# One Silu in place of Identity, Tanh and a product in a transformer layer's feed-forward, with new orders on all engines

## What was changed

The activation is one ScalarE pass with the function Silu, read from PSUM with the bias `b1`, written to the ring `hT`. The buffer `half_z`, VectorE's product step `hidden` and the scaled copy of `b1` are gone. The ring has six places. The orders of all five queues are new; of them the lines are shown that are spoken of later.

```diff
 SYNC_ORDER = """
-    adj.0:0 wo.0:1 xT.1:0 wo.0:2 rows.0:0 heads.0:0-1 ident.0:0 xT.2:0 wo.0:0 w1.0:2 w2.0:1 w1.0:1 heads.1:0-1 w1.0:0
-    adj.1:0 x1.0:0 ctx.0:0-1 xT.3:0 w2.0:2 w2.0:0 rows.0:1 ctx.0:2-3 x_gamma2.0:0 adj.2:0 heads.2:0-1 ctx.1:0-1 x1.1:0
...
+    adj.0:0 xT.1:0 wo.0:1 rows.0:0 heads.0:0-1 ident.0:0 wo.0:2 xT.2:0 w1.0:2 wo.0:0 w1.0:1 x1.0:0 adj.1:0 heads.1:0-1
+    w2.0:0 xT.3:0 ctx.0:0-1 w1.0:0 w2.0:2 ctx.0:2-3 w2.0:1 rows.0:1 ctx.1:0-1 heads.2:0-1 adj.2:0 x1.1:0 heads.3:0
...
 TENSOR_ORDER = """
-    v.0:0-1@0,1 qk.1:0@2 scores.0:0-1@3,4,5,6 qk.1:1-5@7,0,2,3,4 probsT.0:0@7,0 qk.2:0-3@2,3,1,5 context.0:0@4
-    scores.1:0@7,6 qk.2:4@0 probsT.0:1@4,2 v.1:0-1@3,1 qk.2:5@5 v.2:0-1@7,6 context.0:1@0 probsT.1:0@2,5
-    attention_out.0:0@4 scores.1:1@3,1 context.1:0@2 qk.3:0-2@5,0,3 attention_out.0:1@1 qk.3:3-5@5,0,3 probsT.1:1@4,1
-    scores.2:0-1@5,0,2,3 context.1:1@4 x1T.0:0-1@1,5 attention_out.1:0@0 up.0:0-11@1,5,7,6,1,5,7,4,6,1,5,2
...
+    v.0:0-1@6,7 qk.1:0@0 scores.0:0-1@1,2,3,4 qk.1:1-5@5,6,7,0,1 probsT.0:0@2,5 qk.2:0-3@6,7,0,1 context.0:0@2
+    scores.1:0@3,4 probsT.0:1@5,6 qk.2:4@7 v.1:0@2 qk.2:5@0 v.1:1@6 attention_out.0:0@3 context.0:1@4 scores.1:1@1,5
+    probsT.1:0@7,2 v.2:0-1@0,4 attention_out.0:1@7 context.1:0@1 qk.3:0-5@5,6,2,3,1,7 probsT.1:1@5,6 x1T.0:0@2
+    scores.2:0-1@3,1,7,5 context.1:1@6 x1T.0:1@2 attention_out.1:0@3 up.0:0-7@2,1,0,6,4,2,1,0 attention_out.1:1@6
...
 SCALAR_ORDER = """
-    qk.0:0-5 qk.1:0 w_hi.0:1-2 exp.0:0-3 qk.1:1-4 w_hi.0:5 qk.1:5 probsT.0:0 exp.0:4-7 ctxT_hi.0:0 w_hi.0:4 qk.2:0-3
-    w_hi.0:3 qk.2:4 exp.1:0-2 qk.2:5 exp.1:3 probsT.0:1 probsT.1:0 ctxT_hi.0:1 w_hi.0:6 w_hi.0:8 exp.1:4-6 qk.3:0-2
-    ctxT_hi.1:0 exp.1:7 squares1.0:0-1 qk.3:3-5 probsT.1:1 x1T_hi.0:0-1 exp.2:0-3 ctxT_hi.1:1 silu.0:0-6 exp.2:4-5
-    silu.0:7-8 exp.2:6-7 squares1.1:0-1 silu.0:9-10 ctxT_hi.2:0 silu.0:11 exp.3:0 x1T_hi.1:0-1 exp.3:1-3 silu.1:0-1
...
+    qk.0:0-5 qk.1:0 w_hi.0:2 w_hi.0:1 exp.0:0-3 qk.1:1-5 probsT.0:0 w_hi.0:5 exp.0:4-7 ctxT_hi.0:0 qk.2:0-2 w_hi.0:4
+    w_hi.0:6 qk.2:3 probsT.0:1 exp.1:0-3 qk.2:4 ctxT_hi.0:1 qk.2:5 probsT.1:0 w_hi.0:3 exp.1:4-5 w_hi.0:8 ctxT_hi.1:0
+    exp.1:6 squares1.0:0 exp.1:7 squares1.0:1 qk.3:0-5 probsT.1:1 x1T_hi.0:0-1 exp.2:0-1 ctxT_hi.1:1 exp.2:2-3
+    silu.0:0-3 squares1.1:0 silu.0:4-6 squares1.1:1 silu.0:7-11 exp.2:4 ctxT_hi.2:0 x1T_hi.1:0 exp.2:5 x1T_hi.1:1
+    exp.2:6-7 squares2.0:0-1 silu.1:0-1 ctxT_hi.2:1 silu.1:2 exp.3:0-3 silu.1:3-11 squares1.2:0-1
+    x1T_hi.2:0-1 ctxT_hi.3:0 squares2.1:0 exp.3:4-7 silu.2:0-2 squares2.1:1 silu.2:3-7 ctxT_hi.3:1 silu.2:8-11
+    squares1.3:0-1 x1T_hi.3:0-1 silu.3:0-2 squares2.2:0 silu.3:3-6 squares2.2:1 silu.3:7-11 table.3:0 last_hi.3:1 squares2.3:0
...
 GPSIMD_ORDER = """
-    w_lo.0:1 w_lo.0:0 add_bo.0:0 w_lo.0:7 rstd1.0:0-1 x1_b2.0:0-1 add_gamma2.0:0 add_bo.1:0 hidden_lo.0:0-7
...
+    w_lo.0:0-1 add_bo.0:0 rstd1.0:0-1 w_lo.0:7 x1_b2.0:0-1 hidden_lo.0:0 add_bo.1:0 hidden_lo.0:1-3 rstd1.1:0-1
...
-    RING = 3
+    RING = 6
...
-            def silu_parts(g, f):
+            def silu(g, f):
 
                 act.wait_ge(up_done.sem, up_done.at(g, f + 1))
...
                 nc.scalar.activation(
-                    half_z[:, f % RING, :], bank("up", g, f)[:, 0:NT], ACT.Identity, bias=cols_scaled[:, KD + f : KD + f + 1], scale=0.5
-                ).then_inc(half_z_done.sem, 1)
-                act.wait_ge(half_z_done.sem, half_z_done.at(g, f + 1))
-                nc.scalar.activation(hT[:, f % RING, :], half_z[:, f % RING, :], ACT.Tanh).then_inc(tanh_done.sem, 1)
+                    hT[:, f % RING, :], bank("up", g, f)[:, 0:NT], ACT.Silu, bias=col("b1", f)
+                ).then_inc(hT_done.sem, 1)
...
-            def hidden(g, f):
-
-                dve.wait_ge(tanh_done.sem, tanh_done.at(g, f + 1))
-                nc.vector.scalar_tensor_tensor(
-                    hT[:, f % RING, :], hT[:, f % RING, :], 1.0, half_z[:, f % RING, :], ALU.add, ALU.mult
-                ).then_inc(hT_done.sem, 1)
```

More of the change, by code:

```diff
@@ L34 @@
 SYNC_ORDER = """
-    adj.0:0 wo.0:1 xT.1:0 wo.0:2 rows.0:0 heads.0:0-1 ident.0:0 xT.2:0 wo.0:0 w1.0:2 w2.0:1 w1.0:1 heads.1:0-1 w1.0:0
-    adj.1:0 x1.0:0 ctx.0:0-1 xT.3:0 w2.0:2 w2.0:0 rows.0:1 ctx.0:2-3 x_gamma2.0:0 adj.2:0 heads.2:0-1 ctx.1:0-1 x1.1:0
-    heads.3:0-1 cross.2:0 ctx.1:2-3 cross.2:1 adj.3:0 ctx.2:0-1 cross.3:0 ctx.2:2 x1.2:0 ctx.2:3 ctx.3:0 out.0:0
-    x_gamma2.1:0 ctx.3:1 out.0:1 cross.3:1 x1.3:0 ctx.3:2-3 x_gamma2.2:0 out.1:0-1 x_gamma2.3:0 out.2:0-1 out.3:0-1
+    adj.0:0 xT.1:0 wo.0:1 rows.0:0 heads.0:0-1 ident.0:0 wo.0:2 xT.2:0 w1.0:2 wo.0:0 w1.0:1 x1.0:0 adj.1:0 heads.1:0-1
@@ L39 @@
+    w2.0:0 xT.3:0 ctx.0:0-1 w1.0:0 w2.0:2 ctx.0:2-3 w2.0:1 rows.0:1 ctx.1:0-1 heads.2:0-1 adj.2:0 x1.1:0 heads.3:0
+    x_gamma2.0:0 heads.3:1 ctx.1:2-3 cross.2:0 adj.3:0 ctx.2:0-1 cross.2:1 x_gamma2.1:0 ctx.2:2-3 x1.2:0 cross.3:0
+    out.0:0-1 ctx.3:0-1 cross.3:1 x1.3:0 ctx.3:2-3 out.1:0-1 x_gamma2.2:0 x_gamma2.3:0 out.2:0-1 out.3:0-1
 """
 TENSOR_ORDER = """
-    v.0:0-1@0,1 qk.1:0@2 scores.0:0-1@3,4,5,6 qk.1:1-5@7,0,2,3,4 probsT.0:0@7,0 qk.2:0-3@2,3,1,5 context.0:0@4
-    scores.1:0@7,6 qk.2:4@0 probsT.0:1@4,2 v.1:0-1@3,1 qk.2:5@5 v.2:0-1@7,6 context.0:1@0 probsT.1:0@2,5
@@ L43 @@
-    attention_out.0:0@4 scores.1:1@3,1 context.1:0@2 qk.3:0-2@5,0,3 attention_out.0:1@1 qk.3:3-5@5,0,3 probsT.1:1@4,1
-    scores.2:0-1@5,0,2,3 context.1:1@4 x1T.0:0-1@1,5 attention_out.1:0@0 up.0:0-11@1,5,7,6,1,5,7,4,6,1,5,2
-    attention_out.1:1@7 down.0:0@3 v.3:0@4 down.0:1 context.2:0@6 scores.3:0-1@0,7,1,5 down.0:2-5 down.0:6@2 down.0:7
-    x1T.1:0-1@6,0 down.0:8-11 up.1:0-3@7,6,0,7 context.2:1@6 attention_out.2:0@3 up.1:4-5@0,7 v.3:1@2
-    up.1:6-11@0,6,7,0,1,5 attention_out.2:1@6 down.1:0@7 context.3:0@0 down.1:1-5 down.1:6@4 down.1:7-8 x1T.2:0@1
@@ L48 @@
-    down.1:9 x1T.2:1@2 down.1:10-11 up.2:0-2@5,3,0 attention_out.3:0@6 context.3:1@7 up.2:3-11@1,2,4,5,3,0,1,2,4
-    down.2:0@5 down.2:1 attention_out.3:1@7 down.2:2-5 down.2:6@3 down.2:7-9 x1T.3:0-1@0,1 down.2:10-11
-    up.3:0-6@6,2,4,7,5,0,1 down.3:0@3 up.3:7-8@6,2 down.3:1 up.3:9-11@4,7,5 down.3:2-5 down.3:6@0 down.3:7-11
+    v.0:0-1@6,7 qk.1:0@0 scores.0:0-1@1,2,3,4 qk.1:1-5@5,6,7,0,1 probsT.0:0@2,5 qk.2:0-3@6,7,0,1 context.0:0@2
+    scores.1:0@3,4 probsT.0:1@5,6 qk.2:4@7 v.1:0@2 qk.2:5@0 v.1:1@6 attention_out.0:0@3 context.0:1@4 scores.1:1@1,5
@@ new lines @@
+    probsT.1:0@7,2 v.2:0-1@0,4 attention_out.0:1@7 context.1:0@1 qk.3:0-5@5,6,2,3,1,7 probsT.1:1@5,6 x1T.0:0@2
+    scores.2:0-1@3,1,7,5 context.1:1@6 x1T.0:1@2 attention_out.1:0@3 up.0:0-7@2,1,0,6,4,2,1,0 attention_out.1:1@6
+    up.0:8-9@3,4 down.0:0@2 down.0:1 up.0:10-11@1,6 context.2:0@0 x1T.1:0@3 scores.3:0-1@4,7,1,6 x1T.1:1@5 down.0:2-5
+    down.0:6@0 down.0:7-11 up.1:0-2@3,5,2 attention_out.2:0@0 context.2:1@4 up.1:3-5@3,5,7 v.3:0-1@2,4 up.1:6-8@2,4,3
+    attention_out.2:1@5 down.1:0@7 up.1:9-11@2,4,3 down.1:1-5 x1T.2:0-1@2,4 context.3:0@3 down.1:6@0 down.1:7 up.2:0@5
@@ L51 @@
+    down.1:8-9 up.2:1-3@1,2,4 down.1:10-11 up.2:4-8@6,7,3,5,1 attention_out.3:0@2 context.3:1@0 up.2:9-11@4,6,7
+    down.2:0@3 down.2:1-3 attention_out.3:1@5 down.2:4-5 down.2:6@1 down.2:7-9 x1T.3:0-1@4,0 down.2:10-11
+    up.3:0-11@6,7,2,5,4,0,6,7,2,3,5,4 down.3:0@0 down.3:1-5 down.3:6@6 down.3:7-11
 """
 SCALAR_ORDER = """
-    qk.0:0-5 qk.1:0 w_hi.0:1-2 exp.0:0-3 qk.1:1-4 w_hi.0:5 qk.1:5 probsT.0:0 exp.0:4-7 ctxT_hi.0:0 w_hi.0:4 qk.2:0-3
-    w_hi.0:3 qk.2:4 exp.1:0-2 qk.2:5 exp.1:3 probsT.0:1 probsT.1:0 ctxT_hi.0:1 w_hi.0:6 w_hi.0:8 exp.1:4-6 qk.3:0-2
@@ L55 @@
-    ctxT_hi.1:0 exp.1:7 squares1.0:0-1 qk.3:3-5 probsT.1:1 x1T_hi.0:0-1 exp.2:0-3 ctxT_hi.1:1 silu.0:0-6 exp.2:4-5
-    silu.0:7-8 exp.2:6-7 squares1.1:0-1 silu.0:9-10 ctxT_hi.2:0 silu.0:11 exp.3:0 x1T_hi.1:0-1 exp.3:1-3 silu.1:0-1
-    squares2.0:0 silu.1:2-3 squares2.0:1 ctxT_hi.2:1 silu.1:4-11 squares1.2:0 ctxT_hi.3:0 exp.3:4-7 squares1.2:1
-    x1T_hi.2:0 squares2.1:0 x1T_hi.2:1 squares2.1:1 silu.2:0-2 ctxT_hi.3:1 silu.2:3-9 squares1.3:0 silu.2:10-11
-    squares1.3:1 squares2.2:0 x1T_hi.3:0-1 squares2.2:1 silu.3:0-11 last_hi.3:1 table.3:0
@@ L60 @@
-    squares2.3:0 root3.3:0 squares2.3:1 root3.3:1
+    qk.0:0-5 qk.1:0 w_hi.0:2 w_hi.0:1 exp.0:0-3 qk.1:1-5 probsT.0:0 w_hi.0:5 exp.0:4-7 ctxT_hi.0:0 qk.2:0-2 w_hi.0:4
+    w_hi.0:6 qk.2:3 probsT.0:1 exp.1:0-3 qk.2:4 ctxT_hi.0:1 qk.2:5 probsT.1:0 w_hi.0:3 exp.1:4-5 w_hi.0:8 ctxT_hi.1:0
+    exp.1:6 squares1.0:0 exp.1:7 squares1.0:1 qk.3:0-5 probsT.1:1 x1T_hi.0:0-1 exp.2:0-1 ctxT_hi.1:1 exp.2:2-3
+    silu.0:0-3 squares1.1:0 silu.0:4-6 squares1.1:1 silu.0:7-11 exp.2:4 ctxT_hi.2:0 x1T_hi.1:0 exp.2:5 x1T_hi.1:1
@@ L61 @@
+    exp.2:6-7 squares2.0:0-1 silu.1:0-1 ctxT_hi.2:1 silu.1:2 exp.3:0-3 silu.1:3-11 squares1.2:0-1
+    x1T_hi.2:0-1 ctxT_hi.3:0 squares2.1:0 exp.3:4-7 silu.2:0-2 squares2.1:1 silu.2:3-7 ctxT_hi.3:1 silu.2:8-11
+    squares1.3:0-1 x1T_hi.3:0-1 silu.3:0-2 squares2.2:0 silu.3:3-6 squares2.2:1 silu.3:7-11 table.3:0 last_hi.3:1 squares2.3:0
```

(39 more changed lines are left out.)

## The program it belongs to

```python
# x: (64, 128, 384), adj: (64, 128, 128), D_FF 1536, 8 heads of 48
q, k, v = split_heads(x @ wq + bq), split_heads(x @ wk + bk), split_heads(x @ wv + bv)
scores = einsum('bhqd,bhkd->bhqk', q, k) * 48 ** -0.5 + adj[:, None]
ctx = einsum('bhij,bhjd->bhid', softmax(scores), v)      # then heads merged
h = rmsnorm(x + (ctx @ wo + bo), alpha1, gamma1)
ff = silu(h @ w1 + b1) @ w2 + b2
y = rmsnorm(h + ff, alpha2, gamma2)
out = layernorm(x + y)                                   # no scale, no shift
```

## Baseline

| | |
|---|---|
| time, median of 2 runs | 194.58 us (194.31 to 194.84) |
| profiled execution | 194.35 us; span of its slowest core 192.6 us |
| spans of the 8 cores | 189.7 to 192.6 us |
| TensorE matmul busy | 182.8 us, 95% of the span |
| VectorE busy | 152.6 us, 79% |
| ScalarE busy | 110.6 us, 57% |
| GpSimd busy | 71.3 us, 37% |
| Tanh pass on ScalarE (line 795) | 48 of 418 ns, 20.1 us |
| chain that ended last, by engine | TensorE 77%, DMA 8%, ScalarE 7%, VectorE 3% |

### One profiled run, no edit

The page is one execution under the profiler, slowest core; times in us unless marked ns, Lnnn a source line. Parts: engine busy times, 40 slices in busy tenths (PEclk is TensorE's granted clock), DMA queues, the critical chain, the costliest instruction groups (busy, mean ns, idle before and its releaser), DMA issues.

```text
span 192.6 us, 3909 instructions; the slowest of 8 cores (189.7 to 192.6 us)
## 1 busy us (share of the span) xinstructions
PE 182.8 (95%) x1418; PEld 177.4 (92%) x1418; DVE 152.6 (79%) x325; ACT 110.6 (57%) x323; POOL 71.3 (37%) x80
## 2 busy tenths in 40 slices
PE   7999999997999999999999999999999999999970
PEld 7899899996899999989999999999999999999960
DVE  1474789599999895997889999898597785688744
ACT  3274598954994866890576566436456325665520
POOL 2000202030706464513008962235874651574600
PEclk9999999999999999999999999999999999999997
DMA  5985997996130423006002320244203200200211
GB/s 117 284 252 129 251 299 211 238 331 236 41 133 24 119 57 79 2 5 155 0 2 60 80 78 0 63 124 109 85 2 102 83 4 0 82 3 0 82 41 41
DMA packets 12147, 19.27 MB, mean 100 GB/s; under 512 B 1504, under 2 KB 9952, under 8 KB 12128
## 3 DMA queue, kind: packets, MB, share of 16 engines
q1 hardware_dynamic: 12128, 19.02, 35.2%
HBM read 13.77 MB, written 1.57 MB: 80 GB/s over the span
## 4 chain that ended last, share of the span: by engine, by line
PE 77%; DMA 8%; ACT 7%; DVE 3%; SPq 2%; issue 1%; DVEq 0%
PE psum L515 64%; DMA adj<-adj_in 4%; PE psum L638 4%; ACT probs L743 3%; PE psum L564 3%; PE psum L612 3%; DMA stage<-watt_in 3%; ACT qkT L737 2%; DMA qkT_last<-qkT 2%; PE psum L661 1%; PE psum L622 1%; SPq L471 1%; SPq L431 1%; DVE probs L925 1%; ACT w_hi L719 1%
## 5 line engine op out<-in xcount | busy, mean ns | idle before, releaser
L515 PE MATMUL psum<-x1T_hi,w_hi 128*128 128x256 f32 x162 | 45.6, 281 | 0.0
L515 PE MATMUL psum<-x1T_hi,w_lo 128*128 128x256 f32 x162 | 45.3, 279 | 0.0
L515 PE MATMUL psum<-x1T_lo,w_hi 128*128 128x256 f32 x162 | 45.2, 279 | 0.0
L1130 POOL TENSOR_TENSOR hT_lo<-hT,hT_hi 128x256 fp32r<-128x256 f32 x36 | 29.0, 816 | 41.3 <-DVE hT_hi L1003 41.2
L743 ACT ACTIVATE probs<-probs,neg_max 128x128 f32<-128x128 f32 x64 | 24.9, 392 | 13.9 <-DVE neg_max L933 13.9
L515 PE MATMUL psum<-w_hi,hT_hi 128*128 128x384 f32 x96 | 32.8, 342 | 0.0
L791 ACT ACTIVATE half_z<-psum,cols_scaled 128x256 f32<-128x256 f32 x48 | 22.6, 470 | 17.8 <-POOL hT_lo L1130 10.5
L515 PE MATMUL psum<-w_hi,hT_lo 128*128 128x384 f32 x96 | 32.3, 336 | 0.0
L515 PE MATMUL psum<-w_lo,hT_hi 128*128 128x384 f32 x96 | 32.3, 336 | 0.0
L515 PEld LDWEIGHTS psum<-x1T_hi,w_hi 128*128 128x128 f32 x162 | 30.4, 187 | 0.4 <-issue 0.2
L995 DVE SCALAR_TENSOR_TENSOR hT<-hT,half_z 128x256 f32<-128x256 f32 x48 | 23.6, 508 | 8.8 <-ACT hT L795 8.6
(11 more groups left out here) (113 smaller groups left out, 387.3 us busy)
## 6 DMA issues: line engine op xcount, KB each, us to landing
stage<-w_in SPq DMA_DIRECT2D x6, 768.0 KB, 8.3
probsT<-probs SPq DMA_DIRECT2D x16, 128.0 KB, 2.7
stage<-watt_in SPq DMA_DIRECT2D x8, 192.0 KB, 5.3
x<-x_in SPq DMA_DIRECT2D x4, 384.0 KB, 4.2
x_gamma<-x_in SPq DMA_DIRECT2D x4, 384.0 KB, 3.6
out<-y SPq DMA_DIRECT2D x8, 192.0 KB, 2.0
xT<-xT_in SPq DMA_DIRECT2D x3, 384.0 KB, 3.4
rows<-rows_in SPq DMA_DIRECT2D x1, 960.0 KB, 11.2
```

Source lines behind the costliest of these rows:

```text
L515: done = nc.tensor.matmul(out, left[a](step), right[b](step), start=first and n == 0 and m == 0, stop=last and n == len(steps) - 1 and m == 2,
L1130: nc.gpsimd.tensor_tensor(hT_lo[:, f, :], hT[:, f % RING, :], plain(hT_hi[:, f, :]), ALU.subtract).then_inc(hT_lo_by_pool.sem, 1)
```

## Expected

The prediction took TensorE to bound the kernel where the change acts, with the freed ScalarE and VectorE passes and the table loads beside the path. Sum: 194.6 - 1.4 + 0.2 = 193.4 us, range 191.4 to 196.0.

## On the chip

Slower: a run takes 4.6% more time than it did.

The changed kernel takes 203.49 us (median of 11 runs) against 194.53 us (10 runs): ratio 1.0462, 95% interval 1.043 to 1.0494. It is 9 us slower. The profiled execution took 203.43 us, with a span of 201.7 us on its slowest core; the spans of all eight lie between 198.7 and 201.7 us.

A forecast was written before the change was run, and what follows sets the result against it.

The forecast's parts named there:

- TensorE bounds the kernel, and the freed passes lie beside the path: From 45 to 186 us TensorE's matmuls run without a wait; 20.1 us freed on ScalarE, 23.6 on VectorE, have slack.
- A Silu costs what the Identity costs: On ScalarE, a Silu pass read from PSUM should cost the same as the Identity pass, 470 ns.
- Seven table loads, 9 us of ScalarE, beside the path: Seven Exp/Silu switches in the new ScalarE order, 1.28 us each, spread over 140 us with more idle time.
- The wait of 1.4 us for the probabilities' copy goes, and small new waits cost 0.2 us: TensorE's wait at group 0's second context step mostly goes, minus 1.4 us; plus 0.2 us for small new waits.
- The way to slower: Last w2 piece 4 us late holds up-projections, softmax loses 1 us: about 199 us; chance of over 2% slower 0.07.

## Review

### Why the prediction was wrong

The forecast was 193.4 us, range 191.4 to 196.0, with 7% for slower by over 2%. The kernel took 203.49 us against 194.53.

**The main cause.** The new orders put a long GpSimd step beside a VectorE step that TensorE waits for, twice, and VectorE stood still until GpSimd was done. The first: GpSimd's low half of the last w2 piece (57.4 to 61.2 us) stopped VectorE's two scalings of x1, which took 3.63 us together instead of 1.15. TensorE idled 2.2 us, and the next stretch ran at a granted clock of 0.52 instead of 1.00, which cost 3.3 us more. With that half made by VectorE, and nothing else changed, the kernel took 200.48 us; with the same collision brought into the old kernel, by exchanging GpSimd steps, 197.99 instead of 194.05. The second: GpSimd's 1.93 us addition of gamma2 held VectorE's last low half of the hidden layer for 2.03 us, and TensorE waited 1.6 us. With that low half moved ahead of two normalisations as well, as in VectorE's old order, the kernel took 198.32 us.

**"TensorE bounds the kernel, and the freed passes lie beside the path": right.** With the Tanh pass and the product gone and no table load put in, in the old orders, the time was 194.72 us against 194.32.

**"A Silu costs what the Identity costs": right**, 473 ns against 470.

**"Seven table loads, 9 us of ScalarE, beside the path": right for the new orders.** With Tanh in the place of Silu, so without these loads, the new orders took 203.23 us against 203.49. But the reason given, that ScalarE has more idle time than 9 us in all, is not a reason: in the old orders the single Silu pass brought nine loads, and the kernel took 199.61 us where the same with Tanh for Silu took 194.72. The trace of the old orders with Silu shows one place where this happened: TensorE waited 1.0 us for a bank that two Silus emptied, with a table load just ahead of them. That the place of a load counts, and not the sum, is read from this trace; no run isolates it. The Trainium skill, page "ScalarE: Activation LUTs", section "What ACT_TABLE_LOAD costs", tells of 1283 ns for the load and about 1380 ns of drain. The first is what the trace has; the second isn't seen here: in the old orders with Silu, from the end of the last Exp's accumulator read (78.80 us) to the Silu (80.11 us), it is the load alone.

**"The wait of 1.4 us for the probabilities' copy goes, and small new waits cost 0.2 us": the step that failed.** The 1.4 us did go. I credited the one wait whose releaser had moved forward, and put 0.2 us, from no row, for all the others, in a kernel whose five orders were all rewritten. The new waits of TensorE come to 3.8 us in the two long ones alone, the slower clock to 3.3 us, and ahead of them small waits ate up the 1.4 us gained and 0.8 us more. The credit was too high as well: in the trace of the kernel before the 1.4 us stand on the slowest core alone (0.3 us at most on the others), and the next core is only 0.3 us shorter (192.3 against 192.6 us), so that the slowest core's time had little more than that to gain from it.

**The way to slower was half seen.** I named the late w2 piece and its 3.51 us on GpSimd, and priced it as TensorE's up-projections waiting for the piece. They never did: the piece was ready at 61.2 us, and the first up-projection started at 71.2 us. The harm was to the VectorE steps that ran at the same time and were done at 62.1 us. I priced a GpSimd step by who reads its result, and not by who runs beside it.

**What stays open.** Of the 9 us, the two collisions account for about 5 by the runs (203.5 to 198.3); making the w2 half on VectorE had a price of its own, waits of 1.0 and 0.7 us. By the trace the two cost 2.2 + 3.3 and 1.6 us, 7.1 of 9.15. The rest, some 4 us by the runs, was not isolated; the traces show it as small waits of the new orders. Whether the table loads cost something once the collisions are gone was not run.

### What to carry to other kernels

When orders change, list for each long GpSimd step the VectorE steps that will run beside it, and look whether one of them is on the path: a step's cost is also what it stops. A wait of two microseconds on TensorE can cost more than twice itself through the clock (2.2 us and then 3.3), so price the wait and the stretch behind it; the clock does not fall on every core, but the slowest core sets the time. Before crediting a wait, look whether it stands on all cores or on the slowest alone. Before fusing activations, count the switches between function tables, and see for each which bank or buffer is held during it; comparing their sum with the engine's idle time isn't enough.

### What the hardware showed

- VectorE steps stood still beside a GpSimd step: two scalings took 1.15 us alone, 3.63 and 4.33 us beside GpSimd's split of a weight piece, of 3.8 and 3.5 us. Not every VectorE step does: in the kernel before the maximum over the probabilities, which reads one tensor, took 0.69 us at 50.73 us beside the same split (48.51 to 52.02 us), and 0.68 us at 62.47 us. The Trainium skill tells of this on the page "SBUF — State Buffer", section "SBUF: two separate sides": the pair of ports that the two engines share is an exclusive lock, which a VectorE instruction wants in a 2-port mode or with two inputs in SBUF (then only against a GpSimd one that reads SBUF); whoever starts first has it for the whole instruction, and the other fully blocks. The trace agrees: the scaling reads x and rows, the split reads stage and w_hi, all in SBUF, and the scalings ended 0.95 us (kernel after) and 0.43 us (old kernel with the moved split) behind the split, so what was lost is a wait until the other's end, not a slower pace.
- The granted clock fell to 0.52 after TensorE had idled 2.2 us in the kernel after, and to 0.58 after 2.05 us in the old kernel with the moved split. It stayed at 1.00 through the wait of 1.6 us near the end, and with 0.4 us in the place of the 2.2. The length of the wait doesn't decide it alone: with Tanh for Silu in the kernel after, all cores waited 2.2 us or more there and three of eight kept 1.00; and with both collisions taken away one core fell to 0.50 behind a wait of 1.4 us.
- A switch of table took 1.28 us each time. Nine of them in the old orders cost 5 us (199.61 against 194.72), seven in the new ones nothing measurable (203.49 against 203.23).
